# Issuing the stores of the attention output from GpSimd's queue instead of SyncE's, in a transformer block on one core

## What was changed

`store_o` moves from the program of SyncE to that of GpSimd. For chunks 0 and 1, GpSimd issues the four DMAs after the first two packs of the next chunk; for chunk 2 after the first pair of packs (and biases) of chunk 3; for chunk 3 after its last pack. On SyncE the same calls go away: after the second iteration of chunks 2 and 3, between the first two tiles of the projection, and at the end of its first program. The semaphores, the sizes and the destinations stay.

```diff
@@ sync
-        def store_o(chunk):
-
-            sp.wait_ge(o_copied, BATCHES * (chunk + 1))
-            for j in range(4):
-                t0 = chunk * CHUNK + j * SUB
-                dst = o_dram[:, t0:t0 + SUB].rearrange("(h d) t -> d h t", d=HD)
-                sp.dma_start(dst, o_out[32 * j:32 * j + 32, :, :]).then_inc(o_stored, 16)
-
...
                 iteration(chunk, first + 1, 3 * SLOTS)
-                if chunk > 1:
-                    store_o(chunk - 2)
                 loop(sp, first + 2, ITERS - 4, lambda it: iteration(chunk, it, (it + 2 - first) * SLOTS))
...
         finish_tile(0, 0, True)
-
-        store_o(CHUNKS - 2)
         finish_tile(1, 1, True)
         loop(sp, 1, FT // 2 - 2, pair)
...
             start["load_next_o"](sp, 0, u)
-        store_o(CHUNKS - 1)
@@ gpsimd
+        def store_o(chunk):
+
+            pool.wait_ge(o_copied, BATCHES * (chunk + 1))
+            for j in range(4):
+                t0 = chunk * CHUNK + j * SUB
+                dst = o_dram[:, t0:t0 + SUB].rearrange("(h d) t -> d h t", d=HD)
+                pool.dma_start(dst, o_out[32 * j:32 * j + 32, :, :]).then_inc(o_stored, 16)
+
         for chunk in range(CHUNKS - 1):
             for half in range(2):
-                loop(pool, half * BATCHES // 2, BATCHES // 2, lambda i: pack(chunk, i, half))
+                first, count = half * BATCHES // 2, BATCHES // 2
+                if chunk > 0 and half == 0:
+                    loop(pool, first, 2, lambda i: pack(chunk, i, half), peel=0)
+                    store_o(chunk - 1)
+                    first, count = first + 2, count - 2
+                loop(pool, first, count, lambda i: pack(chunk, i, half))
...
-            loop(pool, half * BATCHES // 4, BATCHES // 4, pair)
+            first, count = half * BATCHES // 4, BATCHES // 4
+            if half == 0:
+                pair(0)
+                store_o(CHUNKS - 2)
+                first, count = 1, count - 1
+            loop(pool, first, count, pair)
+        store_o(CHUNKS - 1)
```

## What the kernel has to compute

```
x = L0_attn_x                                   # (2, 1024, 1024), 2048 tokens
q, k, v = x @ Wq.T + bq, x @ Wk.T + bk, x @ Wv.T + bv      # each -> (B, S, 32 heads, 32)
scores = einsum('bshd,bsgd->bshg', q, k) * inv_sqrt_d
scores = where(scores > 0.001, scores, -inf)
attn = softmax(scores, axis=-1)
o = einsum('bshg,bsgd->bshd', attn, v).reshape(B, S, 1024)
x = layernorm(x + o @ Wo.T + bo)
gate, up = (x / 128) @ w_gate.T, (x / 128) @ w_up.T        # 2752 columns each
inter_q = int8(trunc(clip(silu(gate) * up * 128, -128, 127)))
ffn = int8(trunc(clip(inter_q @ w_down.T * 128, -128, 127)))
out = layernorm(x + ffn)
```

## Where the time went without the edit

| what | value |
|---|---|
| median of 3 runs | 2144.82 us (2142.4 to 2147.32) |
| span of the profiled execution (its own time is only known as this span) | 2140.4 us |
| PE busy | 2083.0 us, 97% |
| DVE busy | 1019.3 us, 48% |
| ACT busy | 790.8 us, 37% |
| POOL busy | 128.5 us, 6% |
| share of PE in the chain that ended last | 95% |
| mean granted TensorE clock | 0.991 |
| 16 stores of o_out, 512 KB each, on SyncE's queue | 7.7 us median from issue to landing |

### Its profile

The page is one execution under the profiler, slowest core; times in us unless marked ns, Lnnn a source line. Parts: engine busy times, 40 slices in busy tenths (PEclk is TensorE's granted clock), DMA queues, the critical chain, the costliest instruction groups (busy, mean ns, idle before and its releaser), DMA issues.

```text
span 2140.4 us, 28600 instructions
## 1 busy us (share of the span) xinstructions
PE 2083.0 (97%) x11136; PEld 1711.9 (80%) x11136; DVE 1019.3 (48%) x1247; ACT 790.8 (37%) x876; POOL 128.5 (6%) x86
## 2 busy tenths in 40 slices
PE   8999999999968999999999999999999999999997
PEld 7878888888857878888888888887788888888885
DVE  3234564565456757343434344466434343434546
ACT  3236666666556743222222222222322222222222
POOL 0001111111112222000000000000000000000000
PEclk9999999999989999999999999999999999999998
DMA  6468569468376367211111112513311111113222
GB/s 203 142 195 235 161 171 232 157 182 212 103 218 181 139 199 249 92 49 49 49 49 49 49 49 82 168 68 113 111 49 49 49 49 49 49 49 133 82 68 92
DMA packets 199880, 249.95 MB, mean 117 GB/s; under 512 B 107280, under 2 KB 156560, under 8 KB 196368
## 3 DMA queue, kind: packets, MB, share of 16 engines
q1 hardware_dynamic: 199824, 249.18, 38.2%
HBM read 190.43 MB, written 58.72 MB: 116 GB/s over the span
## 4 chain that ended last, share of the span: by engine, by line
PE 95%; DVE 3%; issue 1%; ACT 1%; DMA 0%; ACTq 0%; POOL 0%; DVEq 0%; POOLq 0%
PE bank L1616 43%; PE tile_ps L737 25%; PE bank L1638 13%; PE bank L1025 4%; PE proj_ps L821 3%; PE bank L1651 2%; PE pv_ps L768 2%; PE scores_ps L749 1%; PE probs_ps L758 1%; PE o_ps L776 1%; DVE wo_lo L717 0%; DVE x_lo L626 0%; PE bank L1592 0%; PE bank L1669 0%; PE turn_ps L832 0%
## 5 line engine op out<-in xcount | busy, mean ns | idle before, releaser
L1616 PE MATMUL bank<-xt_hi,slot_hi 128*128 128x512 f32 x1376 | 424.1, 389 | 1.3 <-DVE slot_lo L1347 0.7
L1616 PE MATMUL bank<-xt_lo,slot_hi 128*128 128x512 f32 x1376 | 423.7, 389 | 0.0
L1616 PE MATMUL bank<-xt_hi,slot_lo 128*128 128x512 f32 x1376 | 423.6, 389 | 0.0
L1347 DVE TENSOR_TENSOR slot_lo<-raw,slot_hi 128x1024 fp32r<-128x1024 f32 (+2 forms) x124 | 162.3, 1309 | 377.8 <-ACT slot_hi L1189 234.0
L737 PE MATMUL tile_ps<-x_hi,w_hi 128*128 128x512 f32 x768 | 307.2, 400 | 9.4 <-DVE x_lo L626 9.2
L1616 PEld LDWEIGHTS bank<-xt_hi,slot_hi 128*128 128x128 f32 x1376 | 257.9, 188 | 55.3 <-issue 1.1
L1616 PEld LDWEIGHTS bank<-xt_hi,slot_lo 128*128 128x128 f32 x1376 | 258.3, 188 | 53.7
L1616 PEld LDWEIGHTS bank<-xt_lo,slot_hi 128*128 128x128 f32 x1376 | 258.3, 188 | 53.7
L737 PE MATMUL tile_ps<-x_hi,w_lo 128*128 128x512 f32 x768 | 300.6, 391 | 0.0
L737 PE MATMUL tile_ps<-x_lo,w_hi 128*128 128x512 f32 x768 | 299.9, 390 | 0.0
L631 DVE TENSOR_TENSOR w_lo<-w_raw,w_hi 128x1024 fp32r<-128x1024 f32 x96 | 122.7, 1278 | 278.6 <-ACT w_hi L488 278.4
(11 more groups left out here) (122 smaller groups left out, 2161.5 us busy)
## 6 DMA issues: line engine op xcount, KB each, us to landing
w_raw<-in_w_qkv SPq DMA_DIRECT2D x96, 512.0 KB, 3.4
raw<-in_w_gu SPq DMA_DIRECT2D x86, 512.0 KB, 3.3
qkv_scratch<-stage SPq DMA_DIRECT2D x96, 256.0 KB, 2.8
raw<-in_w_d SPq DMA_DIRECT2D x32, 704.0 KB, 4.1
q_in<-qkv_scratch SPq DMA_DIRECT2D x32, 256.0 KB, 6.5
k_in<-qkv_scratch SPq DMA_DIRECT2D x32, 256.0 KB, 9.3
v_in<-qkv_scratch SPq DMA_DIRECT2D x32, 256.0 KB, 12.2
o_scratch<-o_out SPq DMA_DIRECT2D x16, 512.0 KB, 7.7
```

Source lines behind the costliest of these rows:

```text
L1347: return nc.vector.tensor_tensor(dst, src, hi.bitcast(F32), ALU.subtract)
L1616: last = nc.tensor.matmul(ps[:, h * 512:(h + 1) * 512], w[s][:, k, :], xt[:, k, h * 512:(h + 1) * 512], start=(k == 0 and m == 0), stop=(k ...
```

## A guess before measuring

The prediction took TensorE (97% busy) to bound the kernel; of its 7.55 us stall behind chunk 2's store some 3 to 7 us would come back, with no gain elsewhere, giving 2139.5 us, range 2131 to 2152.

## Measured

The kernel now needs 0.55% more time.

The changed kernel took 2156.32 us (median of 4 runs, 2154.35 to 2158.61) against 2144.18 us of the kernel before on the same chip: a ratio of 1.0055 with a 95% interval of 1.0042 to 1.0068, so slower by about 12 us. The span of its profiled execution is 2152.5 us, against 2140.4 us before.

What follows compares the result with a forecast made beforehand.

Steps and rivals of the forecast that it cites:

- SyncE's queue makes TensorE wait in one place, behind the store of chunk 2: In the projection, four stores hold SyncE's queue 6.96 us ahead of a load of o; TensorE stands still for 7.55 us.
- The load goes out at 662.4 and can land near 670, so 3 to 7 us come back: Load of o's fourth piece, in the projection: issued about 7 us earlier than 669.37, returning 3 to 7 of 7.55 us.
- The next copy into o_out would wait 3 to 5 us for the stores: After chunk 2's store: 2 MB landing until about 673 to 676 hold ScalarE for some 3 to 5 of 8.3 us.
- The last store waits on nothing that TensorE lacks: no gain there: Stores of chunks 0 and 1 and the last one: they wait on nothing TensorE lacks, so moving them gains nothing.
- GpSimd's issue time, which no row prices, as the risk: Added issue time on GpSimd, with 10.1 us free per first-stage batch and 5.87 in the projection, against SyncE's 6.96.
- The feared case: GpSimd needs some 25 us per four stores, packs come about 15 us late in three chunks: about 2170 us; slower 0.21.

## Afterwards

### Why the prediction was wrong

The main cause of the measured outcome is a wait in GpSimd's queue: the last of its sixteen DMAs started 9.22 us after the three before it, when the one just ahead had landed. The additions of the bias stand behind it in GpSimd's program, VectorE waited for them, and TensorE idled 10.52 us and then ran two pieces 2.1 us slower, as its granted clock was 0.50 from 793 to 802.5 us. From the last copy into o_out to the end of the kernel it took 12.4 us more. With that one DMA issued by SyncE and the other fifteen left on GpSimd, the kernel took 2145.54 us (ratio 1.001, 1.0 to 1.002) instead of 2156.32 us (1.0055).

- *SyncE's queue makes TensorE wait in one place, behind the store of chunk 2.* The idle was there (7.55 us), and SyncE's four issues did stand ahead of the load. Right as a description of that place, wrong as a cause: taking the issues away moved the load from 669.37 to 666.91 only, and the cast that needs it from 678.88 to 679.55. Nor was it the only place. The kernel before has a longer idle of TensorE, 8.30 us from 634.01: ScalarE had waited 7.43 us for GpSimd's pack of q, and this pack 21.68 us for loads that SyncE issued from 629.48 on, behind a load of the bias that held its queue for 11.77 us. No store stands in front of them, and the idle is 7.0 us after the change.
- *The load goes out at 662.4 and can land near 670, so 3 to 7 us come back.* This step failed, and with it the forecast gain: 1.0 us came back between the eighth copy of chunk 2 into o_out and the last copy. (By its own terms the sum was 2.6 to 4.6 us, 7.55 less a new wait of 3 to 5; the 7 leaves that wait out.) The load stands in SyncE's order behind a store of a transposed tile (x1t) that must land first. Before, that store and the issue behind it were 2.72 us apart; with 2 MB of stores on a second queue at the same time, 6.60 us. The load then took 12.6 us to the cast that needs it, against 9.5 before. The forecast let these 2 MB hold up the next copy into o_out, but neither the load nor the store in front of it. With chunk 2's store cut to an eighth, the two issues were 3.0 us apart, ScalarE and TensorE had no idle there, and that stretch was 9.5 us shorter than after the change: the traffic of the stores was the limit. The Trainium skill's page "DMA: Bandwidth & Descriptors", section "Queues, rings and completion order", says that each DMA engine takes turns between the queues it has work for. The 2.72 us that became 6.60 agree with that.
- *The next copy into o_out would wait 3 to 5 us for the stores.* It did not wait for them there (0.4 us in all, in another chunk). The last of the four landed at 677.6, later than the forecast 673 to 676, but the load of o came later still.
- *The last store waits on nothing that TensorE lacks: no gain there.* No gain was right, but the cost of that store on its new engine was put at nothing, and it measured 12.4 us; without these the time would have been inside the range, and not slower. What stands behind the store there was not looked up. In GpSimd's program these are the biases, the first of which had started at 762.79 us, 15 us ahead of the start of the last copy into o_out. Even so the order alone costs little (0.57 us of idle with three of the four stores in front of the biases).
- *GpSimd's issue time, which no row prices, as the risk.* The direction of the risk was right and its form wrong. Four stores of chunk 2 took 3.11 us at GpSimd, less than the 6.96 us at SyncE, and the packs still waited for TensorE's scores. The feared case, 25 us for each store in three chunks, did not come; a single wait at the sixteenth DMA did, and no row of the kernel before could show it.

What brings that wait is shown so far. It is not the traffic of that moment: with the store of chunk 0 made twice it moved to the fourth DMA of chunk 2's store (13.23 us), still the sixteenth, and the last four went out in 3.11 us. It is not the number of DMAs either: with eight of twenty made smaller and the sum of their rows kept it stayed at the last (9.53 us at the twentieth). It comes with what the queue has been given: these two runs and the changed kernel all fit a limit between fifteen and sixteen DMAs of 512 KB (1024 rows of 512 bytes). Whether it counts rows, bytes or packets is open: the profile has 2304 packets in this queue, 144 for each of the sixteen DMAs, and a limit in packets would fit as well (the late DMA brings the count from 2160 to 2304 in the changed kernel, and from 2224 to 2368 with the eight smaller ones).

What ends the wait is the same in all four runs that have it: the late DMA started about 0.5 us after the one just ahead of it had landed (790.3 and 790.77 in the changed kernel; 798.2 and 798.64, 683.8 and 684.34, 791.7 and 792.23 in the others). So its length, 9.2 to 13.2 us, is the time that the DMAs ahead needed to land. This is read from the times; no run moved that landing by itself, and whether the one ahead or all of the queue has to land was not tested.

Two statements of the Trainium skill fit such a limit: the page "SBUF — State Buffer", section "SBUF size: 192, 224, or 256?", names 16 KiB per partition for the ring of GpSimd's descriptors, and the page "DMA: Bandwidth & Descriptors", section "Terms", gives a descriptor 16 bytes. Its section "The descriptor swizzle" counts one more descriptor for the completion of each DMA on each engine. No run here shows the ring or its descriptors; the 144 packets of a DMA, 9 for each of 16 engines, agree with 65 descriptors only if a packet holds several of them.

The second way from the late DMA to TensorE was found by a run that missed its forecast: with the biases put ahead of the last store, the wait (9.55 us) stayed and the kernel took 2149.83 us (1.0034, 1.002 to 1.0048), as a load of the stored o, which SyncE issues only when all of o is stored, went out at 807.58 instead of 797.81 us.

### What to carry to other kernels

Before DMAs move to another engine's queue, read what stands behind them in that engine's program and how early it ran before; here GpSimd was free enough on average (6% busy) and one late addition cost 12 us. Ask whether the queue or the bytes set the landing: here a store with a waiter behind it (2.72 us, then 6.60) suffered from the traffic of the second queue. And count what a GpSimd queue is given over the whole kernel: here its DMAs took 0.78 to 0.92 us of GpSimd each up to the fifteenth, and the sixteenth started 9 us late, when the one ahead had landed.

### What the runs showed of the hardware that was not expected

- Four DMAs of 1024 rows of 512 bytes occupied GpSimd 3.1 to 3.3 us, against 6.3 to 7.4 us on SyncE's queue; they landed no sooner (8.9 us median from issue, 7.7 before).
- At the sixteenth such DMA GpSimd's queue stood still for 9.2 us (9.55 and 9.53 in two other runs; 13.23 when it fell in a stretch of other traffic), with no instruction in the trace that it waited for; in each of the four it started about 0.5 us after the DMA just ahead of it had landed.
